# Part of the sums for p on GpSimd, and the fillers of the recurrence dealt anew

## The diff under test

Of the twelve partial sums for p in a group, the seven in `TERMS_ON_POOL` are taken by GpSimd, after it has seen the end of the slot's coupling, that is beside the update; the other five stay on VectorE. The states z2, z3, z4 are kept in units in which these sums need no factor (`UNIT`, `OUT_SCALE`); the updates of all stages then have one form, with a factor. The gathered states are looked at in slot 3. `x2` is first multiplied by `ada_scale` in slot 7, then by `rms_x` in slot 9. Head norms, GpSimd's factors and the products are in other slots, and `LINEAR_ON_PE` has ten slots for eleven.

```diff
-        LINEAR_ON_PE = (1, 2, 5, 6, 7, 8, 9, 10, 11, 12, 13)
+        LINEAR_ON_PE = (2, 3, 4, 5, 6, 7, 8, 10, 12, 13)
+
+
+        TERMS_ON_POOL = (0, 1, 5, 6, 9, 10, 14)
...
+    _, _, _, _, PNEXT = linear_terms(H, EPSILON, BETA, RATE)
+    P_UNIT = PNEXT["p"] / PNEXT["q"]
+    UNIT = [PNEXT["q"] / PNEXT["z2"], PNEXT["q"] / PNEXT["z3"], 1 / (P_UNIT * PNEXT["z4"])]
+    LIN1, LIN2, LIN3, LIN4, PNEXT = linear_terms(H, EPSILON, BETA, RATE, UNIT)
...
-    IN_SCALE = [1.0, RATE[0], RATE[1], RATE[2]]
-    OUT_SCALE = [1.0, 1.0, 1.0, RATE[3]]
+    IN_SCALE = [1.0] + UNIT
+    OUT_SCALE = [RATE[0] / UNIT[0], RATE[1] / UNIT[1], RATE[2] / UNIT[2], RATE[3]]
...
+                def beside_update(s):
+
+                    t, stage = divmod(s, STAGES)
+                    step = step_of(n, t)
+                    if s not in TERMS_ON_POOL:
+                        return
+
+                    if stage < 2 and s not in LINEAR_ON_PE:
+                        wait(pool, "rest_ready", rests_of(n, s + 1))
+                    else:
+                        wait(pool, ("lin3a_ready", "lin4a_ready", "lin4_ready", "v2_ready")[stage], step + 1 + stage // 3)
+                    wait(pool, "ic_ready", slot_of(n, s + 1))
+                    if stage == 0:
+                        wait(pool, "q_clipped", step)
+                        wait(pool, "p_ready", step + 1)
+                        nc.gpsimd.tensor_tensor(p_a[:, :], p_st[:, :], q_ring[:, (t - 1) % TS, :], ALU.add
+                                                ).then_inc(S["p_a_ready"], 1)
+                    elif stage == 1:
+                        wait(pool, "p_a_ready", step + 1)
+                        wait(pool, "state_ready", halves_of(n, s))
+                        nc.gpsimd.tensor_tensor(p_b[:, :], p_a[:, :], z[2][:, :], ALU.add).then_inc(S["p_b_ready"], 1)
+                    elif stage == 2:
+                        wait(pool, "p_b_ready", step + 1)
+                        wait(pool, "state_ready", halves_of(n, s))
+                        wait(pool, "p_rawed", step)
+                        nc.gpsimd.tensor_tensor(p_c[:, :], p_b[:, :], z[3][:, :], ALU.add).then_inc(S["p_c_ready"], 1)
+
                 for s in range(SLOTS):
-                    t, stage = divmod(s, STAGES)
-                    if att and s == 1:
+                    if att and s == 2:
                         head_factors(0)
-                    if up and s == 2:
+                    if att and s == 9:
+                        head_factors(1)
+                    if up and s == 3:
                         hold(pool, ("q_sumsq", at(n, 1, 1, 1)), ("q_absmax", at(n, 1, 1, 1)),
                              ("gelu_done", at(n, 1, 4, 0)), ("q_rounded", at(n, 1, 1, 0)))
                         scales("q_scale", k_q, ss_q, mx_q, N, wmean[:, 0:1], at(n, 1, 6, 0))
                     if down and s == 7:
                         factor_x1()
-                    if att and s == 8:
-                        head_factors(1)
-                    if up and s == 12:
+                    if up and s == 13:
                         hold(pool, ("h_total", at(n, 1, 2, 2)), ("h_rounded", at(n, 1, 4, 0)), ("x1_ready", at(n, 1, 1, 0)))
                         scales("h_scale", k_h, sst_h, mxt_h, F, wmean[:, 1:2], at(n, 1, 6, 0))
+                    if rec:
+                        beside_update(s)
...
+                def sum_for_p(name, step, out, to, state, needs):
+                    wait(dve, needs, step + 1)
+                    nc.vector.tensor_tensor(out[:, :], to[:, :], state, ALU.add).then_inc(S[name + "_ready"], 1)
...
-                        add_term(s, p_b, z[2][:, :], P_UNIT * PNEXT["z2"] / PNEXT["p"], p_a, "p_a_ready", "p_b_ready")
+                        if s - 1 not in TERMS_ON_POOL:
+                            sum_for_p("p_b", step, p_b, p_a, z[2][:, :], "p_a_ready")
...
                     if stage == 1:
-                        add_term(s, p_a, q, P_UNIT * PNEXT["q"] / PNEXT["p"], p_st, "p_ready", "p_a_ready")
+                        if s - 1 not in TERMS_ON_POOL:
+                            sum_for_p("p_a", step_of(n, t), p_a, p_st, state_of(s - 1), "p_ready")
                     elif stage == 2:
                         add_term(s, lin4, z[3][:, :], LIN4["z3"], lin4b, "lin4b_ready", "lin4_ready")
-                        add_term(s, p_c, z[3][:, :], P_UNIT * PNEXT["z3"] / PNEXT["p"], p_b, "p_b_ready", "p_c_ready")
+                        if s not in TERMS_ON_POOL:
+                            sum_for_p("p_c", step_of(n, t), p_c, p_b, z[3][:, :], "p_b_ready")
...
-                        if stage < 3:
-                            nc.vector.tensor_tensor(new[:, half(i)], ic[:, half(i)], to[:, half(i)], sign
-                                                    ).then_inc(S["state_ready"], 1)
-                        else:
-                            nc.vector.scalar_tensor_tensor(out=new[:, half(i)], in0=ic[:, half(i)], scalar=RATE[3],
-                                                           in1=to[:, half(i)], op0=ALU.mult, op1=sign
-                                                           ).then_inc(S["state_ready"], 1)
+                        nc.vector.scalar_tensor_tensor(out=new[:, half(i)], in0=ic[:, half(i)], scalar=OUT_SCALE[stage],
+                                                       in1=to[:, half(i)], op0=ALU.mult, op1=sign
+                                                       ).then_inc(S["state_ready"], 1)
...
                 def scale_x2():
+                    wait(dve, "x1_ready", at(n, 2, 1, 1))
+                    wait(dve, "x2T_ps", at(n, 2, 1, 0))
+                    nc.vector.tensor_tensor(x2[:, :], x1[:, :], ada_scale[:, :], ALU.mult).then_inc(S["x2_scaled"], 1)
+
+                def shift_x2():
                     wait(dve, "x1_rms", at(n, 2, 1, 1))
-                    wait(dve, "x2T_ps", at(n, 2, 1, 0))
-                    nc.vector.scalar_tensor_tensor(out=x2[:, :], in0=x1[:, :], scalar=rms_x, in1=ada_scale[:, :],
-                                                   op0=ALU.mult, op1=ALU.mult).then_inc(S["x2_scaled"], 1)
-
-                def shift_x2():
                     wait(dve, "x2_scaled", at(n, 2, 1, 1))
-                    nc.vector.tensor_tensor(x2[:, :], x2[:, :], ada_shift[:, :], ALU.add).then_inc(S["x2_ready"], 1)
+                    nc.vector.scalar_tensor_tensor(out=x2[:, :], in0=x2[:, :], scalar=rms_x, in1=ada_shift[:, :],
+                                                   op0=ALU.mult, op1=ALU.add).then_inc(S["x2_ready"], 1)
...
-                    if att and s == 6:
+                    if att and s == 4:
                         square_qk(1)
...
-                    if up and s == 2:
+                    if up and s == 3:
                         square_q()
...
                         head_sums(0)
+                    if att and s == 4:
+                        head_norm(0)
                     if att and s == 5:
-                        head_norm(0)
-                    if att and s == 7:
                         head_sums(1)
                     if att and s == 13:
                         head_norm(1)
 
                     if down and s == 6:
                         add_x1()
+                    if down and s == 7:
+                        scale_x2()
                     if down and s == 9:
-                        scale_x2()
-                    if down and s == 10:
                         shift_x2()
 
-                    if up and s == 2:
+                    if up and s == 3:
                         largest_q()
...
-            PRODUCTS = {12: (0, 2), 13: (2, 4), 14: (4, 7), 15: (7, 9), 0: (9, 11), 1: (11, 13), 2: (13, 14), 3: (14, 15),
-                        4: (15, 16), 5: (16, 17), 6: (17, 18), 7: (18, 19), 8: (19, 20), 9: (20, 21), 10: (21, 22),
-                        11: (22, 24)}
+            PRODUCTS = {12: (0, 3), 13: (3, 5), 14: (5, 8), 15: (8, 10), 0: (10, 12), 1: (12, 15), 3: (15, 16),
+                        4: (16, 17), 6: (17, 18), 8: (18, 20), 9: (20, 21), 10: (21, 23), 11: (23, 24)}
```

More of the change, by code:

```diff
@@ L3, with linear_terms @@
 from contextlib import ExitStack
-def linear_terms(h, eps, beta, rates):
+def linear_terms(h, eps, beta, rates, units=(1.0, 1.0, 1.0)):
     def add(*terms):
@@ L14, in add @@
         return out
-    q = [{"q": 1.0}] + [{f"z{s}": rates[s - 2]} for s in (2, 3, 4)]
+    q = [{"q": 1.0}] + [{f"z{s}": units[s - 2]} for s in (2, 3, 4)]
     p = [{"p": 1.0}]
@@ L54, in reservoir_ffn_attention_kernel @@
     RATE = [H / 2, H / 2, H, H / 6]
-    LIN1, LIN2, LIN3, LIN4, PNEXT = linear_terms(H, EPSILON, BETA, RATE)
-    P_UNIT = 1 / PNEXT["z4"]
+    _, _, _, _, PNEXT = linear_terms(H, EPSILON, BETA, RATE)
+    P_UNIT = PNEXT["p"] / PNEXT["q"]
+    UNIT = [PNEXT["q"] / PNEXT["z2"], PNEXT["q"] / PNEXT["z3"], 1 / (P_UNIT * PNEXT["z4"])]
+    LIN1, LIN2, LIN3, LIN4, PNEXT = linear_terms(H, EPSILON, BETA, RATE, UNIT)
     LIN4 = {name: factor / RATE[3] for name, factor in LIN4.items()}
```

(30 more changed lines are left out.)

## The computation

```python
def _derivative(q, p, drive, coupling, bias):
    i_couple = jnp.tanh(q) @ coupling.T
    dq = q - q ** 3 / 3.0 - p + drive + i_couple + bias
    dp = EPSILON * (q + ALPHA - BETA * p)
    return (dq, dp)
...
def _rk4_step(q, p, drive, coupling, bias):
    dq1, dp1 = _derivative(q, p, drive, coupling, bias)
    dq2, dp2 = _derivative(q + 0.5 * DT * dq1, p + 0.5 * DT * dp1, drive, coupling, bias)
    dq3, dp3 = _derivative(q + 0.5 * DT * dq2, p + 0.5 * DT * dp2, drive, coupling, bias)
    dq4, dp4 = _derivative(q + DT * dq3, p + DT * dp3, drive, coupling, bias)
    q_next = q + DT / 6.0 * (dq1 + 2 * dq2 + 2 * dq3 + dq4)
    p_next = p + DT / 6.0 * (dp1 + 2 * dp2 + 2 * dp3 + dp4)
    return (jnp.clip(q_next, -CLAMP, CLAMP), jnp.clip(p_next, -CLAMP, CLAMP))
...
x = x + _L0_ffn_ref(_L0_cond_ref(cond_2048, cond_2048, x, coupling, bias), w1, w2)
x = x + _L1_ffn_ref(_L1_cond_ref(x, cond_2048[:, None, :], ...), weight, bias)
```

## The kernel as it stood

| | |
|---|---|
| Median of 3 runs | 858.56 us |
| Profiled execution, span | 855.7 us, 853.7 us |
| Busy: PE, DVE, ACT, POOL | 793.4, 685.4, 494.3, 213.0 us |
| Group 299.93 to 339.06 us: PE, DVE, ACT, POOL busy | 37.48, 34.72, 25.64, 12.38 us of 39.13 us |
| Granted TensorE clock in that group | 1.00 |

### One profiled run, no edit

The page is one execution under the profiler, slowest core; times in us unless marked ns, Lnnn a source line. Parts: engine busy times, 40 slices in busy tenths (PEclk is TensorE's granted clock), DMA queues, the critical chain, the costliest instruction groups (busy, mean ns, idle before and its releaser), DMA issues.

```text
span 853.7 us, 47643 instructions
## 1 busy us (share of the span) xinstructions
PE 793.4 (93%) x18860; PEld 567.1 (66%) x18860; DVE 685.4 (80%) x2863; ACT 494.3 (58%) x1350; POOL 213.0 (25%) x322
## 2 busy tenths in 40 slices
PE   4988998999999999999999999999999998889996
PEld 2545566767776766767777776767774557778862
DVE  3799888989998898989899998989983236678757
ACT  1589565666675666666666766656676423223315
POOL 1000113233324233232333243232335331000000
PEclk9999899999999999999999999999999999999999
DMA  6944111111111111111111011111113121111145
GB/s 183 353 139 156 27 29 35 25 45 33 46 27 48 28 40 44 24 46 25 46 35 48 24 47 43 25 46 25 35 35 92 40 55 49 39 34 40 33 173 197
DMA packets 51380, 53.62 MB, mean 63 GB/s; under 512 B 10508, under 2 KB 36108, under 8 KB 50700
## 3 DMA queue, kind: packets, MB, share of 16 engines
q1 hardware_dynamic: 51212, 51.03, 20.0%
HBM read 34.21 MB, written 12.58 MB: 55 GB/s over the span
## 4 chain that ended last, share of the span: by engine, by line
PE 64%; DVE 12%; issue 7%; DMA 6%; ACT 4%; POOL 3%; SPq 3%; DVEq 0%; POOLq 0%; ACTq 0%
PE PS L1098 58%; DMA q_tok<-q_ring 4%; SPq L339 2%; PE PS L1296 2%; DMA big<-in_w_T 2%; PE PS L1244 2%; DVE z L891 1%; DVE qT L900 1%; DVE cubic L841 1%; PE PS L1215 1%; ACT tanhT L661 1%; ACT wo L502 1%; PE PS L1321 1%; DVE big L741 1%; POOL small L418 1%
## 5 line engine op out<-in xcount | busy, mean ns | idle before, releaser
L1098 PE MATMUL PS<-W_c,tanhT 128*32 128x128 f32 x8192 | 276.2, 275 | 32.9 <-ACT tanhT L661 19.8
L1098 PEld LDWEIGHTS PS<-W_c,tanhT 128*32 128x32 f32 x8192 | 220.4, 110 | 68.8 <-ACT tanhT L661 55.0
L1098 PE MATMUL PS<-W_x,arena 128*32 128x256 f32 (+1 forms) x3088 | 217.8, 381 | 1.4 <-ACT arena L584 1.4
L661 ACT ACTIVATE tanhT<-qT 128x64 f32<-128x64 f32 x510 | 102.3, 247 | 195.4 <-DVE qT L900 194.1
L1098 PEld LDWEIGHTS PS<-W_x,arena 128*32 128x32 f32 (+1 forms) x3088 | 96.3, 110 | 39.4 <-issue 2.2
L444 POOL TENSOR_TENSOR small<-small,minus_half 128x16 f32<-128x16 f32 x32 | 95.6, 2989 | 3.6 <-POOL small L440 2.0
L900 DVE STREAM_TRANSPOSE qT<-z 128x64 f32<-128x64 f32 x384 | 69.6, 219 | 0.0
L891 DVE TENSOR_TENSOR z<-PS,cubic 128x64 f32<-128x64 f32 x288 | 51.0, 218 | 22.4 <-PE PS L1098 17.8
L841 DVE SCALAR_TENSOR_TENSOR cubic<-sq,z 128x128 f32<-128x128 f32 x192 | 54.5, 284 | 16.9 <-ACT sq L495 16.9
L1098 PE MATMUL PS<-wo,arena 128*32 128x512 bf16 x1024 | 66.9, 379 | 0.6 <-ACT arena L571 0.6
L1098 PE MATMUL PS<-wo,r1T 128*32 128x512 bf16 x1024 | 67.4, 379 | 0.0
(11 more groups left out here) (148 smaller groups left out, 1326.9 us busy)
## 6 DMA issues: line engine op xcount, KB each, us to landing
big<-in_w_T SPq DMA_DIRECT2D x2, 4096.0 KB, 17.6
arena<-in_x SPq DMA_DIRECT2D x64, 64.0 KB, 2.1
q_tok<-q_ring SPq DMA_DIRECT2D x256, 16.0 KB, 1.8
x_tok<-in_x SPq DMA_DIRECT2D x64, 64.0 KB, 1.9
x_dram<-x SPq DMA_DIRECT2D x64, 64.0 KB, 1.9
v_dram<-v_tok SPq DMA_DIRECT2D x64, 64.0 KB, 1.9
W_x<-v_dram SPq DMA_DIRECT2D x64, 64.0 KB, 2.2
big<-x_dram SPq DMA_DIRECT2D x2, 2048.0 KB, 12.3
```

Source lines behind the costliest of these rows:

```text
L661: nc.scalar.activation(tanhT[:, half(i)], qT[:, half(i)], ACT.Tanh, scale=RATE[stage] if stage < 3 else 1.0).then_inc(S["tanh_ready"], 1)
L1098: return nc.tensor.matmul(o, a, b, start=start, stop=stop)
```

## Timing with the edit

The kernel now needs 1.5% less time.

The kernel takes 841.50 us (median of 4 runs, 840.88 to 842.61) against 858.37 us before (median of 4 runs); the ratio is 0.9854, with a 95% interval from 0.9815 to 0.9893. The time lies in the range of the prediction, 6.5 us above its likeliest case.

What follows compares the result with a forecast made beforehand. The recurrence's matmul engine was taken as the bound, its one hole 1.69 us: 39.12 - 1.69 - 0.22 - 0.3 + 0.55 = 37.5 us a group; 15 x 1.6 = 24 us, 858.6 to about 834 us. Predicted 835 us, range 823 to 850.

Steps and rivals of the forecast that it cites:

- a wait for a gather: Slot 2: VectorE idles at the largest of the gathered states (1.85 and 1.51 us), with update and next coupling behind it.
- The hole: TensorE's one gap in the group shown, 1.69 us in slot 2; looking one slot later removes it, -1.69 us a group.
- -0.22 us for one linear term less on TensorE: Recurrence group: one slot fewer has its linear term on the matmul engine, worth 0.22 us from start to start.
- -0.3 us for slot 10: Seven sums of 0.20 us leave VectorE; that pays only where VectorE was late, about 0.3 us in slot 10.
- +0.55 us for slots that the chain or VectorE would end: Slots 2 and 7 have fewer matmuls than the 2.05 us chain (+0.15); slots 7 and 11 end on VectorE's work (+0.4).
- the period of 37.5 us: Length of a recurrence group after the change: 39.12 - 1.69 - 0.22 - 0.3 + 0.55 = 37.5 us.
- 1.6 was forecast: Gain of each group in us, counted for 15 groups that have both the recurrence and the gathered states.
- 0.3 to 0.5 us for a sum: Time of one sum on GpSimd, estimated from its small 128x16 operation, which takes 0.26 us.
- strongest way to the other side: GpSimd sums beside the update hold VectorE's reads 0.5 us each, 3.5 us a group against 1.6 saved: about 887 us.
- done before the update and its transposes end: Each GpSimd sum should finish before the update and its transposes (0.55 us) end.
- the forecast 24: Whole kernel: 15 groups x 1.6 = 24 us saved, 858.6 to about 834 us.

## Review

### Why the prediction was right, and where it was off

**The main cause, as forecast: a wait for a gather.** The look, VectorE's search for the largest of the gathered states, stood in slot 2 ahead of the state update; while it waited for the gather, the update and with it TensorE's next coupling waited too. With the look in slot 3 and nothing else changed, a group (four steps, 16 slots of one coupling each) lasted 37.65 us in the mean where it had lasted 38.71 us, and the kernel took 843.6 us against 856.8 us. The whole change took 841.5 us against 858.4 us. The second cause is the new deal of products and linear terms, which alone gave 846.9 us. The two overlap, since the deal also shortens the wait (0 to 1.40 us in the loop, for 1.2 to 1.9 us); together, with the sums left on VectorE, they gave 842.2 us and 37.03 us a group, no more than the changed kernel's 37.15 us. Nothing else of the change is needed for its gain.

**The hole was taken for one in every group.** The prediction subtracted 1.69 us from a period of 39.12 us, read between two neighbouring groups. Of the 13 spacings before, four are 37.06 to 37.66 us, without a wait. The mean was 38.71 us, and the hole was worth 1.1 us a group (38.71 to 37.65 with the look moved alone), over a third less than forecast. The starts of one instruction in all groups would have shown it.

**The rest was taken for a loss and was a gain.** The prediction had -0.22 us for one linear term less on TensorE, -0.3 us for slot 10 and +0.55 us for slots that the chain or VectorE would end, together about nothing. The deal gave 0.6 us (37.64 to 37.03 us in groups without a wait). The slots for which a loss was reckoned got shorter, by the work moved out of them: slot 2 from 2.22 us (without a wait) to 2.04 us, slot 7 from 2.39 to 2.21 us with the wait for GpSimd's sum in it, and slot 11, which VectorE was to lengthen, from 2.70 to 2.27 us with one product less. Slot 10, which was to gain 0.3 us, got no shorter (2.39 to 2.44 us, with one product more). Of the 0.6 us, 0.22 us are the linear term by the distance of its rows; the rest was not taken apart. So the period of 37.5 us came out as 37.14 us, and, as the mean before was 38.71 and not 39.12 us, the gain of a group came out as 1.46 us (38.71 to 37.25) where 1.6 was forecast: two errors of opposite sign. That the sum came so near is luck; that the look's wait would go, and TensorE then have no hole left, was foreseen.

**The sums on GpSimd: harmless, and of no use.** The estimate was 0.3 to 0.5 us for a sum; it takes 0.458 us. The update beside it isn't slowed: an update of half a state takes 219 ns before and after, so the forecast's strongest way to the other side (each sum holds VectorE up for its whole length) didn't come about. But the step "done before the update and its transposes end" failed: VectorE waited 13 times for the last partial sum, 3.3 us in all. With all sums back on VectorE the group lasted 37.02 us for 37.15 us, and 0.11 us of this difference lie in the slot with that wait (2.10 us for 2.21 us). The seven operations of 0.20 us that came back cost nothing, so they fell into slots that TensorE's matmuls end anyway.

**Where the rest of the forecast went.** The loop's gain was not the kernel's gain. The attention starts 20.8 us earlier (695.68 to 674.91 us), 3 us short of the forecast 24, and from there to the end the profiled run takes 164.4 us for 158.0 us. Both are one execution; the medians (858.4 and 841.5 us) differ by 16.9 us, so in them about 4 us are given back. The code of the attention is the same; TensorE's granted clock is not. Windows over the first 118 us of the attention, before and after (us, busy of PE, PEld, DVE, ACT, POOL, then clock, DMA share, GB/s):

```profile
695.68:813.68 118.00, 108.32 (x2332) 91.50 (x2332) 85.30 (x145) 35.35 (x48) 9.86 (x16) 0.99 0.17 50
```

```profile
674.91:792.91 118.00, 108.80 (x2248) 90.75 (x2249) 80.00 (x136) 33.31 (x45) 9.82 (x16) 0.93 0.13 37
```

A stretch of the same matmuls, in different rounds of the attention, shows the price. Timeline of PE before, then after:

```profile
764.07 0.59 PE L1098 MATMUL PS<-q_tok,W_x 64*64 64x33 f32 x26 [1.82 <-issue]
764.59 3.72 PE L1098 MATMUL PS<-wo,W_c 128*128 128x256 f32 x16
```

```profile
709.55 0.60 PE L1131 MATMUL PS<-q_tok,W_x 64*64 64x33 f32 x26 [1.82 <-issue]
710.08 5.41 PE L1131 MATMUL PS<-wo,W_c 128*128 128x256 f32 x16
```

Both stand behind a hole of 1.82 us in which TensorE waited for nothing that the profile shows. Before, the 16 matmuls behind it took 3.72 us; after, the clock fell to its lower level, 1.2 GHz, and they took 5.41 us. Such drops come in or just behind all four holes of this kind after the change, and behind one of the four before it. In the six kernels of this study that reach the attention 13 us or more earlier, the changed one among them, this section took 162.2 to 166.5 us; in the one that reached it no earlier (drive loads issued later) 158.4 us. The time at the lower clock accounts for the difference: in the eight profiled executions it was 3.4 to 20.5 us of this section, and with half of it taken off, the section takes 155.0 to 157.0 us in every one. Why a hole brings a drop in one kernel and not in the other was not tried and stays open.

**Why the gather landed late: what the traces point to.** In groups that wait, the look starts 5.5 to 6.2 us after the gather's first issue in the kernel before, and 4.5 to 5.5 us after it in the changed kernel with the look put back in slot 2. The drive loads issued right behind the gather are not the reason: issued in slot 5 instead, they left the kernel at 857.3 us against 855.5 us, and the waits at 1.15 to 1.89 us. The DMA queues of the page before have another row (packets, MB, share of the 16 engines):

```profile
q8 instruction: 149, 2.44, 1.2%
```

These are packets of 16 KB, 149 of them for the 37,720 matmuls and weight loads before and 148 for 37,464 after; by these numbers they carry TensorE's own instructions, some 256 to a packet. In all nine groups of the loop that waited before the change, one of them starts 1.3 to 2.0 us after the issue of the gather's last piece, 15 of that piece's 16 small packets (4 bytes, one behind every 1 KB) are done 1.6 us after its issue, and the piece lands 1.08 to 1.12 us after the instruction packet has ended. For the six looks without a wait all 16 are done by then.

This also fits what the new deal did to the wait. It has 16 matmuls and weight loads fewer in a group, so the packets fall elsewhere: with the deal alone the look waited at most 0.27 us in the earlier groups, where a packet starts before the last piece is issued, and 0.8 to 1.4 us in the last six groups of the loop, where one starts 0.7 to 1.2 us behind that issue. The holes in the attention look alike: in the eight kernels, 31 of 32 end 1.2 to 1.5 us after such a packet. No run moved these packets, so this is argued from the times in the traces and not shown by a change.

### What to carry to other kernels

When a wait stands in a loop, read the start of one instruction in every turn before multiplying: the mean spacing, not a typical pair, is what the change is worth. An operation taken off an engine gains only in the slots that this engine ends; before moving it elsewhere, ask which slots those are, and whether a reader on the old engine will now wait for the new one. A read of data that a DMA brings belongs behind the slowest landing seen and not the typical one (here 4.0 us and 1.8 us), as long as its own reader has the slack.

### What the hardware showed that was not expected

- GpSimd takes 0.458 us (0.452 to 0.464) to add two tiles of 128x128 f32, and VectorE's update with one operand in PSUM keeps its 219 ns beside it. VectorE's operations with two SBUF operands right behind do not: the mean of two of them (the linear terms of z2) went from 250 to 268 and 266 ns, with single ones at 377 and 347 ns; with all sums back on VectorE it was 249 and 250 ns. The Trainium skill, "SBUF — State Buffer", section "SBUF: two separate sides", says that a VectorE instruction with two SBUF inputs and a GpSimd instruction that reads SBUF exclude each other for a whole instruction; the direction agrees with these rows, and the delay seen is about 0.1 us where the two overlap.
- A gather piece of 16 KB lands in 1.8 us by the median of all 256, but the last one of the group shown, on which everything waited, took 4.00 us, and in all nine waiting groups of the loop it took 3.39 to 4.00 us. The Trainium skill, "DMA: Bandwidth & Descriptors", section "Anatomy of one DMA — SWDGE (gpsimd) path", puts the fixed cost of a DMA at about 2.0 us, for another way of issuing; the median here is near it, and the last piece of this group takes twice that.
- TensorE's holes of 1.3 to 2.6 us in the attention, put down to issue, cost more than their length when the clock falls behind them: 16 matmuls took 5.41 us for 3.72 us.
